# Softmax sums applied after the value product, as rows made by DMA, in an attention and feed-forward kernel

## What was changed

The exponentials stay undivided. The reciprocal sums of a pair, a column for each head and half of the queries, are written to DRAM by one DMA and read back by two as rows, each copied over the 64 partitions of its head. VectorE multiplies the value product by these rows (`o_scale`) into a new buffer; ScalarE copies its high part and GpSimd makes the low part. The null value is no longer added to each result: its product with Wo is one constant row, made once by a job "CB" in the first batch, and VectorE adds it to each output of the Wo product into `a_sb`. The transposes wait for the exponentials, the next value product for `o_scale`. The loads of weight chunks 4 to 7 and the other loads and stores are spread over the steps in the order of the DMA issues.

```diff
+        r_rows = sb("r_rows", [P, ROWS, N])
+        o_full = sb("o_full", [P, ROWS, N])
...
+                for p in range(PAIRS):
+                    if attends(b):
+                        spread_rows(b, p)
+                    for c in CHUNK_LOADS.get((b, p), []) if isinstance(b, int) else []:
+                        load_chunk(c)
+                    slot_loads(b, p)
+
+            def spread_rows(b, p):
+
+                n = PAIRS * b + p
+                s, slot = (2 * p) % RING, p % ROWS
+                sp.wait_ge(rdenom_done, n + 1)
+                sp.dma_start(row_slots[slot].rearrange("(g q) -> q g", q=P),
+                             rdenom[:, s:s + 2, :].rearrange("p i t -> p (i t)"),
+                             allow_slow_non_contiguous=True).then_inc(rows_out, 16)
+                sp.wait_ge(rows_out, 16 * (n + 1))
+                src = row_slots[slot:slot + 1].rearrange("o (i q) -> (o i) q", i=2)
+                for i in range(2):
+                    sp.dma_start(r_rows[DH * i:DH * (i + 1), slot, :],
+                                 src[i:i + 1, :].broadcast_to([DH, N])).then_inc(r_in, 16)
...
+            def o_low(b, p):
+
+                n = PAIRS * b + p
+                pool.wait_ge(o_hi, n + 1)
+                g.tensor_tensor(o_l[:, p % PAIRS, :], o_full[:, p % ROWS, :], view(o_h[:, p % PAIRS, :]),
+                                ALU.subtract).then_inc(o_split, 1)
...
                 for p in range(PAIRS):
+                    if p != 3 and pair_runs(b, p - 3) and inside(b, 0, B - 1):
+                        o_low(b, p - 3)
...
                     if attends(b):
                         if p < PAIRS - 1:
                             bias_scores(b, p + 1)
...
-            def normalise_even(b, p):
-
-                s = (2 * p) % RING
-                act.wait_ge(rdenom_done, PAIRS * b + p + 1)
-                for qt, (c, w) in enumerate(((1, P), (C0 + 1, N))):
-                    i = a.activation(score[:, s, c:c + w], score[:, s, c:c + w], ACT.Copy,
-                                     scale=rdenom[:, s, qt:qt + 1])
-                i.then_inc(even_done, 1)
...
             def o_high(b, p):
                 n = PAIRS * b + p
-                act.wait_ge(pv_done, n + 1)
+                act.wait_ge(o_scaled, n + 1)
...
-                a.activation(o_h[:, p % PAIRS, :], O_ps[:, 0:N], ACT.Identity,
-                             bias=nv_col[:, :]).then_inc(o_hi, 1)
+                a.activation(o_h[:, p % PAIRS, :], o_full[:, p % ROWS, :], ACT.Copy).then_inc(o_hi, 1)
...
-            def normalise_odd(b, p):
...
-            def o_low(b, p):
+            def o_scale(b, p):
                 n = PAIRS * b + p
-                dve.wait_ge(o_hi, n + 1)
-                v.scalar_tensor_tensor(out=o_l[:, p % PAIRS, :], in0=O_ps[:, 0:N], scalar=nv_col[:, :],
-                                       in1=view(o_h[:, p % PAIRS, :]), op0=ALU.add,
-                                       op1=ALU.subtract).then_inc(o_split, 1)
+                dve.wait_ge(pv_done, n + 1)
+                dve.wait_ge(r_in, 32 * (n + 1))
...
+                v.tensor_tensor(o_full[:, p % ROWS, :], O_ps[:, 0:N], r_rows[:, p % ROWS, :],
+                                ALU.mult).then_inc(o_scaled, 1)
...
-                pe.wait_ge(even_done, n + 1)
-                pe.wait_ge(odd_done, n + 1)
+                pe.wait_ge(exp_done, 4 * (n + 1))
...
-                    pe.wait_ge(o_split, n)
+                    pe.wait_ge(o_scaled, n)
...
+                elif kind == "CB":
+
+                    pe.wait_ge(nv_done, 1)
+                    chunk_split(pe, 3)
+                    for p in range(PAIRS):
+                        last = three(bank[:, 0:DIM], nv_h[:, :], nv_l[:, :], wo_h[:, p, :], wo_l[:, p, :],
+                                     p == 0, p == PAIRS - 1)
```

More of the change, by code:

```diff
@@ L47 @@
 RING = 8
+ROWS = 4
 STEADY = [
@@ L76 @@
     B + 1: []}
-PER = {"F2": 2, "W": 2, "X": 1, "Q": 4, "HT": 1, "F1": 4, "KV": 1, "BT": 1}
+PER = {"F2": 2, "W": 2, "X": 1, "Q": 4, "HT": 1, "F1": 4, "KV": 1, "BT": 1, "CB": 1}
 G_BANKS = 3
@@ L88 @@
 CHUNK_LOW = {(0, 0): [2], (0, 1): [3], (0, 7): [6], (1, 0): [7]}
+CHUNK_LOADS = {(0, 0): [4], (0, 1): [5], (0, 4): [6], (0, 5): [7]}
 SHIFT_COLS = 512 // FM
@@ L189, in build @@
         out_sb = sb("out_sb", [P, TT, DIM])
+        a_sb = sb("a_sb", [P, TT, DIM])
+        c_row = sb("c_row", [P, DIM])
+        nv_h, nv_l = sb("nv_h", [P, P], F32R), sb("nv_l", [P, P], F32R)
         row_sb = sb("row_sb", [P, 2 * DIM + DH])
@@ L234, in build @@
         scores_done, shifted, exp_done = sem("scores_done"), sem("shifted"), sem("exp_done")
-        rdenom_done, even_done, odd_done, trans_done = (
-            sem("rdenom_done"), sem("even_done"), sem("odd_done"), sem("trans_done"))
+        rdenom_done, trans_done = sem("rdenom_done"), sem("trans_done")
+        rows_out, r_in, o_scaled = sem("rows_out"), sem("r_in"), sem("o_scaled")
+        nv_hi, nv_done, c_ready, a_taken = sem("nv_hi"), sem("nv_done"), sem("c_ready"), sem("a_taken")
         pT_even, pT_odd, pv_done = sem("pT_even"), sem("pT_odd"), sem("pv_done")
         o_hi, o_split, v_ready = sem("o_hi"), sem("o_split"), sem("v_ready")
-        full = {k: sem(f"{k}_full") for k in ("F2", "W", "X", "Q", "HT", "F1", "KV", "BT")}
+        full = {k: sem(f"{k}_full") for k in ("F2", "W", "X", "Q", "HT", "F1", "KV", "BT", "CB")}
         xT_hi, hT_hi, k_ready = sem("xT_hi"), sem("hT_hi"), sem("k_ready")
@@ L245, in build @@
         a_normed, u_ready, out_ready = sem("a_normed"), sem("u_ready"), sem("out_ready")
-        emptied = {"F2": out_ready, "W": a_normed, "X": xT_split, "Q": q_ready, "HT": hT_split,
-                   "F1": u_ready, "KV": kv_ready, "BT": b1_done}
+        emptied = {"F2": out_ready, "W": a_taken, "X": xT_split, "Q": q_ready, "HT": hT_split,
+                   "F1": u_ready, "KV": kv_ready, "BT": b1_done, "CB": c_ready}
         x_stats, x_aggr, x_vare, x_rstd, xn_ready = (
@@ L258, in build @@
         dve_passed, pool_passed, pe_passed = sem("dve_passed"), sem("pool_passed"), sem("pe_passed")
+        row_slots = nc.dram_tensor("row_slots", (ROWS, 2 * N), F32, kind="Internal").ap()
         block = ctx.enter_context(nc.Block())
@@ L403, in batch @@
                     sp.dma_start(bias[:, lo:hi, :], bias_rows[:, lo:hi, :]).then_inc(bias_in[3], 16)
-                    for c in range(4, 8):
-                        load_chunk(c)
                     return
@@ L410, in batch, with slot_loads @@
                     load_x(b + 1)
-                if inside(b, 1, B):
+                for p in range(PAIRS):
[16 more added lines that the diff above has]
+                                 src[i:i + 1, :].broadcast_to([DH, N])).then_inc(r_in, 16)
+            def slot_loads(b, p):
+                if p == 2 and inside(b, 1, B):
                     if not (isinstance(b, int) and b == 1):
@@ L420, in batch @@
                     sp.dma_start(xres, rows.rearrange("(t p) c -> p t c", p=P)).then_inc(xres_in, 16)
-                if inside(b, 1, B - 2):
+                if p == 3 and inside(b, 1, B - 2):
                     sp.wait_ge(mask_ready, b + 1)
                     load_mask(b + 1)
-                if inside(b, 2, B + 1):
-                    for t in range(TT):
+                for t in range(TT):
+                    if p == 5 + t and inside(b, 2, B + 1):
                         sp.wait_ge(out_ready, TT * (b - 2) + t + 1)
@@ L532, in batch @@
                     return
+                if isinstance(b, int) and b == B:
+                    for p in range(-3, 0):
+                        o_low(b, p)
                 for p in range(PAIRS):
+                    if p != 3 and pair_runs(b, p - 3) and inside(b, 0, B - 1):
+                        o_low(b, p - 3)
+                    if p == 4 and pair_runs(b, 0) and inside(b, 0, B - 1):
+                        o_low(b, 0)
                     if attends(b):
@@ L699, in batch @@
                     a.activation(k_h[:, 0:C1 + 1:C1], nk_col.broadcast_to([P, 2]), ACT.Copy).then_inc(nk_hi, 1)
+                    a.activation(nv_h[:, :], nv_col.broadcast_to([P, P]), ACT.Copy).then_inc(nv_hi, 1)
                     act.wait_ge(wkv_in, 32)
@@ L736, in batch @@
                         even_transposed(b, p - 1)
-                    if attends(b):
-                        normalise_even(b, p)
                     for kind, j, c, _ in early:
@@ L859, in attention_stats @@
                 dve.wait_ge(full["W"], n)
-                v.bn_stats(a_st[:, t, :], bank[:, 0:DIM]).then_inc(a_stats, 1)
+                v.tensor_tensor(a_sb[:, t, :], bank[:, 0:DIM], c_row[:, :], ALU.add).then_inc(a_taken, 1)
+                dve.wait_ge(a_taken, n)
+                v.bn_stats(a_st[:, t, :], a_sb[:, t, :]).then_inc(a_stats, 1)
                 aggregate(a_st, a_mv, a_var, t, a_stats, a_aggr, a_vare, n)
@@ L864, in attention_norm @@
                 n = TT * (b - 1) + t + 1
```

(36 more changed lines are left out.)

## The program it belongs to

```python
k = jnp.concatenate([nk, k], axis=1)
v = jnp.concatenate([nv, v], axis=1)
sim = jnp.einsum('bhid,bjd->bhij', q, k) + bias
sim = jnp.where(causal_mask, neg, sim)
sim = jnp.where(mask_p[:, None, None, :], sim, neg)
attn = jax.nn.softmax(sim, axis=-1)
out = jnp.einsum('bhij,bjd->bhid', attn, v)
out = out.transpose(0, 2, 1, 3).reshape(b, n, INNER)
x1 = layernorm(out @ Wo, g_out)
...
z = jax.nn.silu(layernorm(x1) @ w1 + fc1_bias) @ w2 + fc2_bias
return x + x1 + 0.5 * z
```

## Where the time went without the edit

| | before |
|---|---|
| median of three runs | 456.15 us |
| span of the profiled execution | 459.6 us |
| TensorE busy | 411.8 us (90%) |
| VectorE busy | 361.9 us (79%) |
| ScalarE busy | 310.2 us (67%) |
| GpSimd busy | 238.6 us (52%) |
| mean granted TensorE clock | 0.940 |

### Profiler output for the unedited kernel

One profiled execution on the slowest core, in us unless ns is written; L12 is line 12 of the kernel. 1 busy time (PEld: TensorE's weight loads), 2 busy tenths in 40 slices (PEclk: granted clock), 3 DMA queues, 4 the chain that ended last, 5 costly groups with the idle time before them and its releaser, 6 DMA issues.

```text
span 459.6 us, 10844 instructions
## 1 busy us (share of the span) xinstructions
PE 411.8 (90%) x3244; PEld 363.8 (79%) x3244; DVE 361.9 (79%) x1226; ACT 310.2 (67%) x976; POOL 238.6 (52%) x289
## 2 busy tenths in 40 slices
PE   5676997786999999899989999999989999959996
PEld 5575985575988978798878788888879788849895
DVE  4476589879797898969896989789887978488555
ACT  2386579647788577956886688758795788358313
POOL 4259245446365627744566455563674376443244
PEclk9569599798899999999999999999999999979999
DMA  7642060100000010001000010001000000000000
GB/s 238 236 173 92 5 202 2 49 1 0 2 28 2 13 35 29 0 0 46 26 0 0 11 34 26 0 11 34 26 0 11 11 23 1 13 13 2 24 23 24
DMA packets 12763, 16.85 MB, mean 37 GB/s; under 512 B 2368, under 2 KB 10816, under 8 KB 12608
## 3 DMA queue, kind: packets, MB, share of 16 engines
q1 hardware_dynamic: 11872, 14.59, 9.8%
q10 hardware_dynamic: 864, 1.92, 1.2%
HBM read 14.41 MB, written 2.10 MB: 36 GB/s over the span
## 4 chain that ended last, share of the span: by engine, by line
PE 39%; DVE 25%; issue 17%; ACT 7%; POOL 7%; DMA 2%; DVEq 1%; SPq 0%; ACTq 0%; POOLq 0%
PE G_ps L1097 8%; PE G_ps L1099 7%; PE G_ps L1098 7%; DVE score L924 6%; PE O_ps L1226 5%; PE T_ps L1210 4%; POOL score L475 3%; DVE scratch L824 3%; DVE pT L948 3%; ACT score L634 3%; PE S_ps L1191 2%; PE S_ps L1196 2%; DVE score L939 2%; DMA scratch<-in_wq 2%; DVE o_l L953 2%
## 5 line engine op out<-in xcount | busy, mean ns | idle before, releaser
L634 ACT ACTIVATE score<-score,neg_max 128x129 f32<-128x129 f32 (+1 forms) x256 | 113.6, 447 | 39.6 <-DVE neg_max L924 39.2
L475 POOL TENSOR_TENSOR score<-maskrow,bias 128x386 f32<-128x386 f32 x128 | 118.6, 951 | 11.0 <-PE T_ps L1210 9.6
L924 DVE CUSTOM_DVE_ANT_0 score<-S_ps,score 128x129 f32<-128x129 f32 (+1 forms) x256 | 76.2, 352 | 20.4 <-PE S_ps L1197 20.3
L505 POOL TENSOR_TENSOR y_l<-scratch,y_h 128x512 fp32r<-128x512 f32 x28 | 36.0, 1287 | 87.9 <-ACT y_h L627 87.9
L643 ACT ACTIVATE score<-score,rdenom 128x128 f32<-128x128 f32 (+1 forms) x128 | 51.2, 449 | 35.6 <-DVE rdenom L932 35.6
L1226 PE MATMUL O_ps<-pT,v_live 128*64 128x256 f32 (+1 forms) x512 | 58.4, 350 | 13.0 <-DVE o_l L953 12.5
L1226 PEld LDWEIGHTS O_ps<-pT,v_live 128*64 128x64 f32 x512 | 33.7, 140 | 32.8 <-issue 20.9
L1210 PE MATMUL T_ps<-ident,score 128*128 128x128 f32 x384 | 55.0, 281 | 5.1 <-DVE score L939 4.5
L939 DVE TENSOR_SCALAR score<-score,rdenom 128x128 f32<-128x128 f32 (+1 forms) x128 | 57.2, 488 | 2.3
L1210 PEld LDWEIGHTS T_ps<-ident,score 128*128 128x128 f32 x384 | 45.1, 146 | 6.6 <-issue 6.4
L634 ACT ACTIVATION_READ_ACCUMULATOR score<-score,neg_max 128x1 f32 x256 | 48.3, 189 | 0.0
(11 more groups left out here) (115 smaller groups left out, 1179.7 us busy)
## 6 DMA issues: line engine op xcount, KB each, us to landing
xs<-in_x SPq DMA_DIRECT2D x8, 256.0 KB, 2.7
scratch<-in_q SPq DMA_DIRECT2D x4, 512.0 KB, 3.5
scratch<-in_s SPq DMA_DIRECT2D x4, 512.0 KB, 4.4
scratch<-in_x SPq DMA_DIRECT2D x8, 256.0 KB, 2.7
out_rows<-out_sb SPq DMA_DIRECT2D x16, 128.0 KB, 1.7
bias<-in_bias_rows SPq DMA_DIRECT2D x1, 1544.0 KB, 7.5
scratch<-in_wq SPq DMA_DIRECT2D x2, 512.0 KB, 10.9
scratch<-in_wo SPq DMA_DIRECT2D x2, 512.0 KB, 3.5
```

The costliest lines, as they stand in the source:

```text
L475: g.tensor_tensor(score[:, h % RING, :], maskrow[:, :], bias[:, h, :], ALU.subtract).then_inc(score_bias, 1)
L634: a.activation(score[:, s, c:c + w], score[:, s, c:c + w], ACT.Exp, bias=neg_max[:, s, qt:qt + 1], scale=-1.0, accum_out=denom[:, s, qt:qt ...
L924: v.tensor_tensor_reduce(out=score[:, s, c:c + w], in0=S_ps[i][:, s0:s0 + w], in1=score[:, s, c:c + w], scale=1.0, scalar=3.0e38, op0=ALU. ...
```

## Measured

The kernel now needs 87.2% more time.

The changed kernel takes 856.93 us (median of four runs, 855.24 to 859.03) beside 458.52 us for the kernel before in the same comparison: a ratio of 1.872, 95% interval 1.858 to 1.886. That is 398 us more, far outside the forecast.

What follows compares the result with a forecast made beforehand. TensorE was taken to set the pace in settled batches, busy 47.81 of 50 us. Minus 9 us (6 settled, 3 opening) plus 10 (6 new waiting, 2.9 null-value product, 1 at the end) gave 456 us, range 444 to 468.

Steps and rivals of the forecast that it cites:

- The transfers have two steps of slack elsewhere.: DMA transfers of each pair's reciprocals, outside the very end: two steps of slack, with no time charged for them.
- The rival named: Loop of VectorE and ScalarE outlasts TensorE's work in most steps, 0.3 us in 64 pairs: 475 us; slower by over 2%: 0.26.
- a ring in each step: Each step: four shifts, scaling, high part, four exponentials in sequence, 4.1 us, about 4.5 with reciprocal and hand-overs.
- plus one microsecond: Whole kernel: savings and added costs of the change, summed as minus 9 plus 10 us.
- The first two batches were to gain 3 us: Opening two batches, where TensorE waits for others more often: 3 us saved beyond the settled batches' gain.
- 2.9 for the null-value product: Null-value product of 24 matmuls on TensorE: 2.9 us added, at the settled rate of 402 in 47.81 us.
- The settled batches were to gain as much as they lost: Six settled batches: 6 us gained from TensorE's halved waits, 6 us lost to new waiting, one microsecond for each.
- TensorE's waits were to halve in the settled batches: Six settled batches, TensorE idle 2.2 us in 50: if its waits halve, 6 us are saved.

## Afterwards

### Why the prediction was wrong

The main cause: the engine that issues the DMAs (SyncE) waited in place for each pair's write of 512 reciprocals, single 4-byte words side by side in DRAM, and stood 9.7 us in the mean until it was reported done. Its turn became 12.5 us, against 6.3 us a pair in the kernel before, and so it set the pace: 857 us. With the same 512 words 512 bytes apart and the same waits the kernel took 471.3 us, and a write was waited for 1.6 us.

- **The step that failed: "The transfers have two steps of slack elsewhere."** It gave the transfers no duration, though no row of the kernel before showed a write of this shape, and it weighed them only as a delay. Two steps of some 6 us would have covered the delay of one pair. But the waits stood in program order on one engine, so each pair's transfers had to fit into one step, not two. They took two. Nor did it suffice to give the write a step to land: with the wait moved behind the next pair's write the kernel still took 629.75 us, as transfers issued behind a write landed late (a read-back after 8.25 us).
- **The rival named was not the one that came.** The forecast held that the way to a slower kernel was a ring in each step (shifts, scaling, high part, exponentials), at 475 us. It read the ring wrongly: the scaling does not stand behind the four shifts of its step but ahead of them, so the high part is made beside the shifts, and a step with little other work took 2.7 us in place of 4.5. Without the transfers, with all the rest of the change in place, ScalarE waited 38.9 us in 220 us for the scaling, and the kernel took 460.9 us beside 460.4 before.
- **What came out right by luck: the rest of the change is worth about nothing in sum.** The forecast summed it to plus one microsecond; measured without the transfers was a ratio of 1.0025 (0.9992 to 1.0059). In the traces, one of each kernel, two terms cancel. The first two batches were to gain 3 us, less 2.9 for the null-value product, and gained 9.3. The settled batches were to gain as much as they lost and became longer, 50.5 us each in place of 49.0, though VectorE was freed of 43 us and ScalarE of 49 over the whole run. Which part of the change made the opening shorter was not tried.
- **Within that sum, a term was mis-sized.** TensorE's waits were to halve in the settled batches. Between 140 and 360 us, without the transfers, they went from 9.6 to 11.8 us: the wait for the result's low part only moved, from the value product to the Wo product, where GpSimd's subtraction now comes last. TensorE's granted clock was 0.98 there in place of 1.00.
- **The range.** 444 to 468 us was the range for the rest of the change alone. By an estimate from the trace of the changed kernel, a wait above about 5 us puts the turn (wait, 1.1 us for two read issues, 0.4 us for the next write) above the step of 6.3 us; a wait of 3.4 us, with the words 8 bytes apart and ordered by partition, already gave 496.2 us. A slow write had no place in the range.

Two statements of the Trainium skill bear on this. "DMA: Bandwidth & Descriptors", Rules for kernel authors, says that a strided last dimension is turned into one descriptor for each element. The trace agrees: 384 packets a pair fewer with runs of 16 bytes (32,220 in place of 56,796), the difference between 512 and 128. But the count alone isn't what cost here, since the words far apart were as many and as quick as the runs. The same page, Anatomy of one DMA — SWDGE (gpsimd) path, says for DMAs issued from GpSimd that holding the completion back until the data is written "can cause a surprisingly long delay especially when the write target is HBM". For this write, issued from SyncE, the trace shows such a delay: for 6.8 us the DMA engines were busy 0.00 of the time, and the write was not yet done.

With the write made quick, in runs of 16 bytes or with the words 512 bytes apart, the kernel still stands about 11 us behind (471.7 and 471.3 beside 460.4 us). With 16-byte runs VectorE waited 25.4 us for the next inputs, 3.8 us in the kernel before; but these waits are not what it loses against the change without its transfers. With the runs, the reciprocals of the first pair of the third and of the eighth batch stand here:

```profile
135.59 0.17 DVE L967 RECIPROCAL rdenom<-denom 128x4 f32<-128x4 f32 x1
388.33 0.18 DVE L967 RECIPROCAL rdenom<-denom 128x4 f32<-128x4 f32 x1
```

From the third batch on the runs cost nothing (252.7 us for five batches, 252.5 without the transfers); the loss is in the first two batches, where the third reached this point at 135.6 us in place of 123.8. The last weight chunk, whose load stands behind the first pairs' transfers in SyncE's order, was loaded at 64.2 us in place of 55.0. That this makes up the loss was not tried.

What stays open is why neighbours are slow. The runs show that most of the cost lies between the end of the movement in the records and the report of it, and that it is gone when each word has 64 bytes to itself or the words come as 16-byte runs. Whether a stretch of DRAM finishes its words one by one, or words from different DMA engines hinder each other, wasn't separated.

### What to carry to other kernels

Price a new DMA by its shape before counting slack: single 4-byte words to neighbouring DRAM addresses are a case of their own, and keeping 16-byte runs together, or spacing the words, took the wait from 9.7 to between 1.5 and 1.7 us here. Neither is yet a repair: the runs left the reciprocals in another order than the scaling needs, and with spaced words the rows were not read back from them. When an engine waits in place for a transfer, compare the whole turn with the step that it serves: slack of several steps helps only if several transfers can be under way, and what is issued behind a slow write may land as late (8.25 and 10.92 us here). And relief of engines that don't set the pace, here 43 and 49 us, did not shorten one settled batch. A sum that comes out right can hide two terms that cancel: look at the opening and the settled part apart.

### What the runs showed of the hardware

- 512 words of 4 bytes side by side in DRAM: the write was waited for 9.7 us in the mean. 64 bytes apart 1.7 us, 512 bytes apart 1.6 us, 128 runs of 16 bytes side by side 1.5 us.
- Transfers issued behind such a write on the same queue were late: with the wait one pair later, a read-back took 8.25 us and a 256 KB input load 10.92 us (2.7 us in the median in the kernel before), and the writes came 8.9 us apart in the mean.
- Most of that time is invisible in DMA activity: in the turn looked at, the DMA engines showed a busy share of 0.00 for 6.8 us before the write was reported done. Only the chain of waits and SyncE's own waits name it.
